# Remaining weights and table sources loaded behind the first input, memsets moved behind the barrier, two new orders of work

### What is the reference?

```python
def reference(x, ...):                                # x: (16, 512, 128)
    x = x + layernorm(scan_block(layernorm(x)))
    x = x + layernorm(two_layers(layernorm(x)))
    return x

def scan_block(x):
    xb, z = split(x @ in_proj_w)                      # 256 channels each
    xb = silu(causal_conv(xb, conv_w) + conv_b)
    dt_low, b, c = split(xb @ x_proj_w)               # 8, 16, 16
    dt = softplus(dt_low @ dt_proj_w + dt_proj_b)
    a = -exp(A_log)                                   # (256, 16)
    state = exp(dt * a) * state + dt * b * u          # for every token, u is xb
    y = (sum(state * c) + D_param * xb) * silu(z)
    return y @ out_proj_w

def layer(x):                                         # twice
    q, k, v = split(shift_token(x) @ wqkv)            # 8 heads of 64
    q, k = rotary_xpos(l2norm(q) * qs, l2norm(k) * ks)
    x = x + local_attention(q, k, v, window=64) @ wo
    h = layernorm(shift_token(x)) * lg + lb
    a, g = split(h @ w1 + b1)
    return x + (a * gelu(g)) @ w2 + b2
```

### What was edited?

The load of the remaining weights (`rest`) and of the tables' sources (`stage`) is issued right behind the load of the first input, in round -3, and no longer in round -2. `stage` lands in the tile `kr` of the first attention, where it landed in that of the second, and its wait for the spill of z is gone. The eight memsets of attention tiles, which stood ahead of the barrier, run in `dve_tables`, ahead of round -2 on VectorE. VectorE's wait for `first` is gone from the block ahead of the barrier; TensorE waits for `first` when it enters E. The orders of VectorE and GpSimd exchange some neighbouring steps; in the diff most of the strings only wrap differently.

```diff
--- before.py
+++ after.py
@@ -52,12 +52,12 @@
         "M1 A1 B1 A2 M1 E1 A2 B1 A1 E3 A1 E1 M2 A1 B1 E1 A2 E1 B1 M3 E1"),
     "dve": (
         "C3 A2 B1 A1 B1 A1 B1 A1 B3 A1 B1 A1 B2 A1 M1 B1 A1 B1 A1 B1 M1 B2 A1 B1 A1 B1 M1 A2 M1 B2 A1 B1 A1 B3 M1 "
-        "B1 A1 B1 A1 M1 A2 B4 A2 M1 A1 B1 A1 B3 M1 A3 M1 A1 B1 M1 B1 E1 M1 A2 B1 A1 B3 A1 M1 B4 M1 B3 M1 B1 A2 M1 "
-        "E1 B2 M1 B2 M1 A1 B2 A1 M1 A2 M1 B2 M1 B2 A2 M1 A2 M1 A2 M1 A2 M1 B1 A2 M1 A2 M1 A2 E1 M1 A1 E1 A1 B1 A2 "
-        "M1 B1 M1 B1 M1 E2 M1 A1 E1 M1 A2 M1 E2 A1 E1 M1 B1 M4 B1 A1 M1 E1 B1 M1 A2 E1 B1 A1"),
+        "B1 A1 B1 A1 M1 A2 B4 A2 M1 A1 B1 A1 B3 M1 A3 M1 A1 B1 M1 B1 E1 M1 A3 B4 A1 M1 B4 M1 B3 M1 B1 A2 M1 E1 B2 "
+        "M1 B2 M1 A1 B2 A1 M1 A2 M1 B2 M1 B2 A2 M1 A2 M1 A2 M1 A2 M1 B1 A2 M1 A2 M1 A2 E1 M1 A1 E1 A1 B1 A2 M1 B1 "
+        "M1 B1 M1 E2 M1 A1 E1 M1 A2 M1 E2 A1 E1 M1 B1 M4 B1 A1 M1 E1 B1 M1 A2 E1 B1 A1"),
     "pool": (
-        "F4 C1 A1 B1 A1 B1 M2 B1 A2 M1 B1 M1 B1 M2 B2 M2 A1 B1 M2 B1 A2 M2 A1 M1 B2 M1 B1 A1 B1 M1 B1 M1 B2 A1 M4 "
-        "A1 M1 A2 M1 A1 M1 A2 M44"),
+        "F4 C1 A1 B1 A1 B1 M2 B1 A2 M1 B1 M1 B1 M2 B2 M2 A1 B1 M2 B1 A2 M2 A1 M1 B3 A1 M1 B1 M1 B1 M1 B2 A1 M5 A3 "
+        "M1 A1 M1 A2 M44"),
     "sp": "M1 F2 M6 C1 M2 E1 M12 B1 S2 M1 S1",
 }
 
@@ -252,7 +252,7 @@
         u, zs, dt_abs = late, wb.kr[:, 2:4, :], wb.m2
         dt, du = wb.k_t[:, 0:2, WIN:], wb.k_t[:, 2:4, WIN:]
         residual = wb.v[:, :, 0:2, 0:DH]
-        stage = wb.kr[:, :, :].rearrange("p c n -> p (c n)")
+        stage = wf.kr[:, :, :].rearrange("p c n -> p (c n)")
         rot = stage[:, 0:4 * NT * DH].rearrange("p (q t d) -> p q t d", q=4, t=NT)
         scl = stage[:, 4 * NT * DH:4 * NT * DH + DEPTH * 4 * DH].rearrange("p (l q d) -> p l q d", l=DEPTH, q=4)
         mask_f = stage[:, 3 * T:]
@@ -350,6 +350,8 @@
                 E.wait_ge(*wb.summed(b - 3, 7))
             e.dma_start(x_in[:, :, :], a["x"][b:b + 1, :, :].rearrange("b (t p) d -> p (b t) d", p=P)).then_inc(
                 x_loaded.sem, 16)
+            if b == 0:
+                sp_tables(E, e)
             yield
 
         def sp_spill(E, e, b):
@@ -420,6 +422,7 @@
                 yield
 
         def pe_enter(E, e, b):
+            E.wait_ge(*w_loaded(0))
             E.wait_ge(*e_normed(b))
             if b > 2:
                 E.wait_ge(*wb.x_added(b - 3))
@@ -1123,20 +1126,18 @@
 
         def sp_tables(E, e):
             e.dma_start(rest[:, :], a["rest"]).then_inc(rest_loaded.sem, 16)
-            E.wait_ge(*z_stored(0))
             e.dma_start(stage, a["stage"]).then_inc(tables_loaded.sem, 16)
 
         def dve_constants(E, e):
             for column, value in ((eps, EPS), (log8, math.log(8.0))):
                 e.memset(column, value)
+
+        def dve_tables(E, e):
             for w in (wf, wb):
                 e.memset(w.h_t[DH:, 0:1], 0.0)
                 e.memset(w.k_t[:, :, 0:WIN], 0.0)
                 e.memset(w.v[:, :, :, :], 1.0)
                 e.memset(w.vs[WIN:, 0, :, :], 0.0)
-            E.wait_ge(*w_loaded(0))
-
-        def dve_tables(E, e):
             E.wait_ge(*a_exp(0))
             e.tensor_scalar(a_neg[:, :], a_neg[:, :], -1.0, None, ALU.mult).then_inc(a_made.sem, 1)
             E.wait_ge(*tables_loaded(0))
@@ -1173,7 +1174,7 @@
         nc.all_engine_barrier()
 
         with nc.Block() as block:
-            block.sync(program("sp", dict(C=sp_end, B=sp_back, M=sp_state, F=sp_steps, E=sp_enter, S=sp_spill), sp_tables, -2))
+            block.sync(program("sp", dict(C=sp_end, B=sp_back, M=sp_state, F=sp_steps, E=sp_enter, S=sp_spill)))
             block.gpsimd(program("pool", dict(C=pool_end, B=pool_back, A=pool_front, M=pool_state, F=pool_steps)))
             block.scalar(program("act", dict(C=act_end, B=act_back, A=act_front, M=act_state, F=act_steps, E=act_enter),
                                  act_tables, -2))
```

### What did one profiled run look like?

The page is one execution under the profiler, slowest core; times in us unless marked ns, Lnnn a source line. Parts: engine busy times, 40 slices in busy tenths (PEclk is TensorE's granted clock), DMA queues, the critical chain, the costliest instruction groups (busy, mean ns, idle before and its releaser), DMA issues. The chain is left out here.

```text
span 2499.5 us, 44220 instructions
## 1 busy us (share of the span) xinstructions
PE 1932.1 (77%) x15808; PEld 1125.4 (45%) x15936; DVE 1922.3 (77%) x3637; ACT 1824.0 (73%) x4051; POOL 1781.3 (71%) x1668
## 2 busy tenths in 40 slices
PE   2156779787888879797888879787888979787865
PEld 0013445363645445363545535363544535363634
DVE  3457797988879797887979797887979697887442
ACT  2245778786877878697877868687887878686643
POOL 0869596886959596896959597895959697793020
PEclk8566999999999999999999999999999999999987
DMA  3544333434433333434332333433333343330000
GB/s 128 140 110 113 103 87 93 110 84 117 103 103 89 105 95 91 110 86 119 100 103 80 107 99 100 109 88 111 98 102 90 99 102 99 106 93 9 6 5 9
DMA packets 116108, 231.28 MB, mean 93 GB/s; under 512 B 24880, under 2 KB 57648, under 8 KB 115632
## 3 DMA queue, kind: packets, MB, share of 16 engines
q1 hardware_dynamic: 115888, 228.44, 33.7%
HBM read 185.42 MB, written 42.99 MB: 91 GB/s over the span
## 5 line engine op out<-in xcount | busy, mean ns | idle before, releaser
L614 DVE TENSOR_TENSOR_SCAN hs<-da,dbu 128x512 f32<-128x512 f32 x512 | 623.7, 1218 | 126.7 <-POOL dbu L642 61.3
L659 POOL TENSOR_TENSOR gy<-hs,bc 128x512 f32<-128x512 f32 x512 | 651.2, 1272 | 44.2 <-DVE hs L614 39.6
L642 POOL TENSOR_TENSOR dbu<-spread,bc 128x512 f32<-128x512 f32 x512 | 651.2, 1273 | 11.1 <-DMA spread<-steps 11.1
L590 ACT ACTIVATE da<-spread,rest 128x512 f32<-128x512 f32 x512 | 360.4, 704 | 203.3 <-DVE hs L614 184.5
L690 PE MATMUL b_bank<-rest,h_t 128*128 128x512 f32 x384 | 238.8, 719 | 59.5 <-DVE kr L893 51.2
L950 POOL TENSOR_TENSOR kr<-kr,rn 128x512 f32<-128x512 f32 x256 | 264.2, 1042 | 21.3 <-DVE kr L893 9.3
L690 PE MATMUL f_bank<-rest,h_t 128*128 128x512 f32 x384 | 218.6, 662 | 25.0 <-DVE kr L893 17.0
L567 PE MATMUL y_sum<-gy,rest 128*32 128x512 f32 x1024 | 145.7, 643 | 94.6 <-POOL gy L659 94.3
L341 PE MATMUL f_bank<-first,kr 128*128 128x128 f32 x768 | 135.0, 309 | 89.8 <-DVE kr L893 66.4
L868 DVE TENSOR_REDUCE ss<-sq 128x8 f32<-128x512 f32 x256 | 173.5, 678 | 38.7 <-ACT sq L784 38.4
L341 PE MATMUL b_bank<-first,kr 128*128 128x128 f32 x768 | 123.5, 298 | 95.3 <-DVE kr L893 85.4
(11 more groups left out here) (172 smaller groups left out, 4913.5 us busy)
## 6 DMA issues: line engine op xcount, KB each, us to landing
spread<-steps SPq DMA_DIRECT2D x256, 512.0 KB, 4.6
bc<-bc_rows SPq DMA_DIRECT2D x32, 512.0 KB, 7.7
steps<-k_t SPq DMA_DIRECT2D x32, 512.0 KB, 2.7
gate<-gates SPq DMA_DIRECT2D x32, 512.0 KB, 5.7
gates<-kr SPq DMA_DIRECT2D x16, 512.0 KB, 2.8
gates<-late SPq DMA_DIRECT2D x16, 512.0 KB, 3.7
sq<-in_x SPq DMA_DIRECT2D x16, 256.0 KB, 2.8
x<-in_x SPq DMA_DIRECT2D x16, 256.0 KB, 4.9
```

The source lines that it names most:

```text
L590: e.activation(da[:, :], spread[:, slot(b, s // 2), 0, :], ACT.Exp, scale=a_neg[:, s:s + 1]).then_inc(decayed.sem, 1)
L614: e.tensor_tensor_scan(hs[:, s % 2, :], da[:, :], dbu[:, s % 2, :], 0.0, ALU.mult, ALU.add).then_inc(scanned.sem, 1)
L642: e.tensor_tensor(dbu[:, s % 2, :], spread[:, slot(b, s // 2), 1, :], bc[:, s % 2, :], ALU.mult).then_inc(fed.sem, 1)
L659: e.tensor_tensor(gy[:, s % 8, :], hs[:, s % 2, :], bc[:, 2 + s % 2, :], ALU.mult).then_inc(read_out.sem, 1)
```

### What were the times without the change?

| | us |
|---|---|
| median of 3 runs | 2503.13 (2499.84 to 2508.37) |
| profiled execution | 2501.36 |
| its span | 2499.5 |
| busy PE / DVE / ACT / POOL | 1932.1 / 1922.3 / 1824.0 / 1781.3 |

### Faster or slower?

Change in run time: -0.42%.

The kernel with the change took 2495.45 us in the median of 15 runs (2485.18 to 2499.58), beside 2504.31 us for the kernel before, measured again in 15 runs (2492.45 to 2520.83). The ratio is 0.9958 with a 95% interval of 0.9939 to 0.9977: 10.5 us gained, by the interval between 5.8 and 15.3. The profiled execution took 2496.32 us, its span is 2494.5 us.

A forecast was written before the change was run, and what follows sets the result against it. The prediction took a lone chain in the first 66 us, then a full GpSimd, to bound the kernel. Links of 6.1 and 5.73 us, together 11.8, came off 2503.1 us, giving 2491 us, between 2482 and 2499.

The forecast's parts named there:

- The two saved links: Start chain up to the first scan: earlier first input, 6.1 us, and no ScalarE wait for weights, 5.73 us; together 11.8 us.
- the length of the table work: VectorE behind the moved memsets, ahead of the first scan: table work taken as 7.5 us, ending near 53.5 us.
- The first input: Kernel start: with only two column memsets ahead of the barrier, its load is issued at about 1.5 us, saving 6.1 us.
- ScalarE's wait for the remaining weights: Ahead of the step sizes' exponentials: weights loaded right behind the input are there long before, removing a 5.73 us wait.
- The memsets fit into the gap ahead of the first scan: VectorE, during spill and reload: 6.5 us of memsets behind the last clamp fit, with about 2.5 us to spare.
- The new orders of VectorE and GpSimd at 0: Each of 16 rounds: exchanging a few neighbouring steps counts 0, with an error of some tenths of a us per round.
- The loss of 1 us in each of 16 rounds: First attention: later GpSimd norm steps delay TensorE's turns, losing 16 us against 11.8 won, giving 2507 us; slower had chance 0.04.
- From then on GpSimd is full: Behind the first 66 us: GpSimd is full, so what is saved ahead of that point moves everything behind it.
- the sum: Whole kernel: the 11.8 us saved at the start come straight off 2503.1 us, giving 2491.3 us.

### Why was the prediction right?

Forecast were 2491 us and a gain of 11.8 us, between 2482 and 2499. Measured were 2495.45 us in the median, a gain of 8.9 us between the medians and of 10.5 us by the ratio of 0.9958 (0.9939 to 0.9977), an interval of 5.8 to 15.3 us. The direction, the mechanism and the place were right. The two saved links were a little shorter than forecast, the length of the table work was wrong, the reason why the saving should reach the end was wrong, and one cost of the rounds was not seen.

**The main cause.** The kernel starts with a chain that has nothing beside it: load, norm, entry, step sizes, spill, reload, first scan. The change shortens it by 11.42 us (the first scan starts at 56.36 us in place of 67.78), and the gain of 10.5 us is this head start, as far as the scatter lets one tell. With the early loads and late memsets but the old orders of work, the kernel took 2499.0 us beside 2507.72, a ratio of 0.9952 (0.9931 to 0.9973); with the new orders alone it took 2507.14, a ratio of 0.9995 (0.9982 to 1.0008). So the start brings the gain.

**The first input, 6.1 us forecast, 5.48 measured.** The eight memsets on VectorE did hold the barrier, and with it the load of the first input. Its issue moved from 7.94 to 1.84 us, not to 1.5, and the input took 3.5 us to its reader in place of 2.9, as the first weights (landed at about 4.4 us) were still ahead of it. With the memsets moved alone, the first scan came at 62.68 us and the kernel took 2500.21 us beside 2507.72.

**ScalarE's wait for the remaining weights, 5.73 us forecast, 5.53 measured.** ScalarE's load of its function table, which had waited for these weights, started 11.01 us earlier, 5.48 of which is the input. With the loads moved alone, the first scan came at 64.24 us and the kernel took 2502.59 us beside 2507.72, so this link counts too. The last 0.4 us to the first scan, which the forecast did not have, come from GpSimd, whose two products of step size and input took 2.48 us in place of 2.85, with less of VectorE's table work beside them. The three parts add up to 11.4.

**The memsets fit into the gap ahead of the first scan: right, with more room than forecast.** They took 6.4 us, forecast 6.5. VectorE's table work behind them was taken at 7.5 us from the rows of before, and that step was wrong: it took 3.2 us (47.50 to 50.7). Before, its first cast ran beside GpSimd's additions and took 1.27 us for what takes 0.21 without them, and the eight table products took 4.89 us in place of 2.76. So the tables were ready at 50.7 us and not at 53.5, and the room to the first scan was 5.6 us and not 2.5. The error cost the forecast nothing, as the work fitted either way. The length of an instruction in a trace can hold another engine's work.

**The new orders of VectorE and GpSimd at 0: right within the scatter.** The orders alone make a ratio of 0.9995 (0.9982 to 1.0008). One cost of theirs shows in the traces. The work runs in rounds of about 140 us, from the last GpSimd product of one sequence's scan stage to that of the next; the second of these stretches lasted 137.6 to 137.8 us in the three profiles with the new orders and 136.0 to 136.1 in the five with the old ones, 1.7 us once. The loss of 1 us in each of 16 rounds, which would have made 2507 us, did not come: the 12 steady rounds add up to 1697.9 us in the kernel before and to 1697.9 with the new orders alone. With the small product of VectorE (last point below) taken out, they add up to 1683.6 us in the kernel after and 1680.6 in the kernel before, 0.25 us a round, which is within the error of some tenths that the forecast gave.

**"From then on GpSimd is full": wrong as a reason.** The forecast let the saving reach the end because GpSimd had no slack behind the first scan. In the steady rounds of the kernel before, GpSimd is busy for 111.3 of 140 to 143 us, VectorE for 118 to 120 and TensorE for 116 to 120. No engine is full; each stands idle for 20 us and more of a round, waiting for others. That a gain arrives is measured, 10.5 us (5.8 to 15.3). That the head start does so whole is not.

**What the sum took for granted was that rounds are alike.** They are not. In each round VectorE computes a 128x4 product for the shift of the norm at the entry. Where it meets GpSimd's back-to-back products badly, it takes 2.8 us in place of 0.3 and the round lasts about 2 us longer (142.6 against 140.5 us on average, 72 rounds of six profiles). With a memset in place of this product, which leaves out the mean in that norm for 15 sequences, no steady round was over 141.1 us. The profiled execution after had 9 held-up rounds in 12 and the one before had 5. That is 4.5 us, and with the 1.7 us of the second stretch it is the 6.2 us by which the lead of the kernel after, taken at the last product of each scan stage, shrinks from 11.6 us at the first sequence to 5.4 at the last. Whether the change itself shifts the odds of a held-up round is not settled by 72 rounds. With the memset in both kernels they took 2473.57 and 2484.77 us in the median, 11.2 us apart, near the whole head start. But these are 5 and 6 runs, the spans of the two profiled executions differ by 8.1 us, and the lead shrinks in them too, from 10.6 to 4.4 us, with no round held up. Of this, 1.6 us are the second stretch; the rest stays open. So a loss of some us on the way, by the new orders or by chance, is not excluded, and the interval of 5.8 to 15.3 us holds the whole head start as well as two thirds of it.

### What carries over to other kernels?

A chain with nothing beside it, at the start or the end, is worth its length: list what holds each link (a barrier held by setup work, a load issued late behind a wait that another tile makes needless) and sum the links. Here they came to 11.4 us, and 10.5 (5.8 to 15.3) arrived at the end. Work that is pushed off such a chain needs a gap of its own, and a gap beside GpSimd's products is not free for VectorE. When single executions of one kernel scatter by 20 us and more (2492.45 to 2520.83 here), follow one marker per round through the trace and look for an instruction whose length jumps between two values. Here, taking it out was worth 21 us, twice the change; the kernel before still scattered over 12.9 us without it, so it is not the only source.

### What did the runs show of the hardware?

- A VectorE instruction with two inputs in SBUF waits for GpSimd's products, and the wait is shown as its own length. The 128x4 product took 0.16 us where GpSimd stood idle (8.53 us in the kernel after), mostly about 0.33 or 2.79 us beside running products and up to 3.75, and in the kernel before it was passed by two products that started after it (1242.23 and 1243.46 us, against 1242.01). A memset of the same tile took 0.06 us beside the same work. The Trainium skill states in "SBUF — State Buffer", section "Summary: rules for kernel authors", that where a VectorE instruction has two SBUF inputs and the GpSimd instruction reads SBUF, the one that issues second blocks until the first finishes. This trace agrees on the blocking; but here the instruction let two later products go ahead as well, so that one product's length (1.3 us) is no bound on the wait.
- Casts with a single input wait too: the 128x128 cast to bf16 took 1.27 us beside GpSimd's additions (kernel before) and 0.21 us without them (kernel after).
- The other way round, GpSimd's pair of 128x512 additions took 4.06 us with VectorE's table products beside it (loads moved alone) and 2.49 without (kernel after).
- The scan, whose one input is in PSUM, did not wait: all 512 scans of each trace took 1.19 to 1.23 us, beside GpSimd's products too.
